# Reordering TensorE's up and down products between two uses of a PSUM bank in a fused attention and mixture-of-experts block

## The diff under test

Six reorderings, in the programs of TensorE and ScalarE; no product and no copy is added or removed.

- Block 1's choice (route) rows use bank 3 (B_KV + 1) instead of bank 0.
- Steps with f = 0 and b >= 2: one of the two up products moves ahead of the output and gate products; ScalarE takes its silu ahead of the gate.
- Step 9: the attention transpose stands between the two halves of the down product, ahead of the third qkv product.
- Step 10: the last qkv product stands behind two up products, directly ahead of the query.
- Steps with f = 2: the query goes ahead of the choice rows' transposes, and its copy ahead of their copy.
- Steps with f = 3 and b >= 2: one up product stands ahead of the query, one behind the mix logits.

```diff
--- before.py
+++ after.py
@@ -244,7 +244,7 @@
 
         def route_bank(q):
 
-            return B_D if q < LAST - 1 else B_Q
+            return (B_D, B_KV + 1)[q] if q < LAST - 1 else B_Q
 
         def mix_bank(e):
 
@@ -658,9 +658,9 @@
                 b, f = divmod(s, BT)
                 e = s - LAG
 
-                def silus(c0):
+                def silus(c0, n=2):
                     if 0 <= e < NBLK * E1:
-                        for c in range(c0, c0 + 2):
+                        for c in range(c0, c0 + n):
                             silu(e * FC + c)
 
                 def query(s):
@@ -680,9 +680,10 @@
                     if live(b - 2):
                         gwT_evac(b - 2)
                     attended(s)
+                    silus(2, 1)
                     if live(b - 1):
                         gate_evac(b - 1)
-                    silus(2)
+                    silus(3, 1)
                 if f == 1:
                     silus(0)
                     query(s)
@@ -695,17 +696,23 @@
                     silus(2)
                     if live(b + 1):
                         qkv_evac(BT * (b + 1) + 1)
+                    if b == 2:
+                        attended(s)
+                    if live(b + 1):
                         qkv_evac(BT * (b + 1) + 2)
-                    attended(s)
+                    if b != 2:
+                        attended(s)
                 if f == 2:
-                    if live(b + 1):
+                    if live(b + 1) and b != 2:
                         qkv_evac(BT * (b + 1) + 3)
                     if b >= 2 and live(b - 1):
                         xhat2(b - 1)
                     silus(0)
+                    if b == 2:
+                        qkv_evac(BT * (b + 1) + 3)
+                    query(s)
                     if live(b - 3):
                         h3T_evac(b - 3)
-                    query(s)
                     if b == 1:
                         xhat2(0)
                         attended(s)
@@ -1465,11 +1472,6 @@
                               start=(c == 0), stop=(c == FC - 1))
                 return last
 
-            def down(bank, w_, h, done, ready, count):
-                for j in range(BT):
-                    last = down_tile(bank, j, w_, h, ready, count)
-                last.then_inc(done, 1)
-
             def h3_transposes(q):
                 t0, n = GROUPS[q]
                 pe.wait_ge(h3_ready, q + 1)
@@ -1536,17 +1538,21 @@
                 b, f = divmod(s, BT)
                 e = s - LAG
 
-                def ups(c0):
+                def ups(c0, n=2):
                     if 0 <= e < NBLK * E1:
-                        for c in range(c0, c0 + 2):
+                        for c in range(c0, c0 + n):
                             up(e * FC + c)
 
-                def downs(ahead=0):
-                    k = e - 1 + ahead
+                def downs(tiles_=range(BT)):
+                    k = e - 1
                     if 0 <= k < LAST * E1:
                         bank = mix_bank(k)
-                        claim(bank, down_added, k + 1)
-                        down(bank, w2_sb[:, k % E1], hid[:, k % 2], down_ps, hid_ready, k * FC)
+                        if tiles_[0] == 0:
+                            claim(bank, down_added, k + 1)
+                        for j in tiles_:
+                            last = down_tile(bank, j, w2_sb[:, k % E1], hid[:, k % 2], hid_ready, k * FC)
+                        if tiles_[-1] == BT - 1:
+                            last.then_inc(down_ps, 1)
                     if LAST * E1 <= k < NBLK * E1:
                         last_downs(0, k)
 
@@ -1577,11 +1583,14 @@
                         warm(10, B_DN)
                     if b == 0:
                         warm(8, B_DN)
+                    if b >= 2:
+                        ups(2, 1)
                     if live(b - 1):
                         out_and_gate(b - 1)
                     if b == 1:
                         warm(6, B_DN)
-                    ups(2)
+                    if b >= 2:
+                        ups(3, 1)
                     if live(b - 2):
                         mix_bias(b - 2)
                     if live(b - 4):
@@ -1599,17 +1608,26 @@
                     ups(2)
                     if live(b + 1):
                         qkv(BT * (b + 1) + 1)
-                    downs()
+                    if b == 2:
+                        downs((0, 1))
+                        attention("a")
+                        downs((2, 3))
+                    else:
+                        downs()
                     if live(b + 1):
                         qkv(BT * (b + 1) + 2)
-                    attention("a")
+                    if b != 2:
+                        attention("a")
                 if f == 2:
-                    if live(b + 1):
+                    if live(b + 1) and b != 2:
                         qkv(BT * (b + 1) + 3)
                     ups(0)
+                    if b == 2:
+                        qkv(BT * (b + 1) + 3)
+                    attention("q")
                     if live(b - 3):
                         h3_transposes(b - 3)
-                    attention("qp")
+                    attention("p")
                     if b == 1:
                         warm(14, B_DN)
                         attention("a")
@@ -1622,10 +1640,15 @@
                     if b != 1:
                         attention("a")
                 if f == 3:
+                    if b >= 2:
+                        ups(0, 1)
                     attention("qp" if b == 1 else "q")
                     if live(b - 1):
                         mix_logits(b - 1)
-                    ups(0)
+                    if b >= 2:
+                        ups(1, 1)
+                    else:
+                        ups(0)
                     attention("a" if b == 1 else "p")
                     downs()
                     ups(2)
```

## The computation

```python
h = layernorm(x) * (1 + ca) + sa
# first half, for each sequence
x1 = h + conv3(h) @ w_pw                      # causal depthwise taps, then pointwise
q, k, v = rope(x1 @ w_qkv)                    # 16 heads of 8
q_phi, k_phi = elu(q) + 1, elu(k) + 1
attn = (q_phi . cumsum(k_phi v)) / (q_phi . cumsum(k_phi) + 1e-6)
gate = sigmoid((x1[t] - x1[t-1]) @ w_gate + b_gate)
x2 = x1 + gate * (attn @ w_o)
h2 = layernorm(x2) * ln_g + ln_b
gw = softmax(h2 @ w_moe_gate)                 # 4 experts, all are computed
ffn = sum_e gw[e] * (silu(h2 @ w1[e] + b1[e]) @ w2[e] + b2[e])
x = x + ga * (x2 + ffn)
# second half: 8 experts, top 2 with capacity 512
h3 = layernorm(x) * (1 + cb) + sb
x = x + gb * top2_moe(h3)                     # gelu experts, gathered by slot
```

## Where the time went without the edit

| | before |
|---|---|
| median of 3 runs | 336.3 us (335.2 to 336.31) |
| profiled execution: time, span | 334.98 us, 333.1 us |
| TensorE matmul (PE) busy | 285.0 us, 86% of the span |
| VectorE (DVE) busy | 222.4 us, 67% |
| ScalarE (ACT) busy | 142.0 us, 43% |
| GpSimd (POOL) busy | 123.7 us, 37% |
| PE busy from 80 to 230 us | 141.2 of 150 us |
| granted TensorE clock from 80 to 230 us | 1.00 of full speed |
| chain that ended last | PE 55%, DVE 21%, issue 8%, POOL 6%, ACT 5% |

### One profiled run, no edit

One profiled execution on the slowest core, in us unless ns is written; L12 is line 12 of the kernel. 1 busy time (PEld: TensorE's weight loads), 2 busy tenths in 40 slices (PEclk: granted clock), 3 DMA queues, 4 the chain that ended last, 5 costly groups with the idle time before them and its releaser, 6 DMA issues.

```text
span 333.1 us, 5270 instructions
## 1 busy us (share of the span) xinstructions
PE 285.0 (86%) x1786; PEld 225.6 (68%) x1786; DVE 222.4 (67%) x713; ACT 142.0 (43%) x275; POOL 123.7 (37%) x145
## 2 busy tenths in 40 slices
PE   8999879897998999988999989999637899999900
PEld 6564544464776877666877779879526789999800
DVE  4389999989689867698861944466880745556206
ACT  3374342479153665244353674663000654333200
POOL 3201671392002043113003273454768235456730
PEclk9999999999999999999999999999958799999975
DMA  7997012000300000000000001011111313211138
GB/s 241 406 387 282 0 36 92 0 0 7 122 0 2 0 3 1 1 2 0 0 2 0 3 32 34 0 35 35 48 40 50 122 48 85 92 33 47 48 134 276
DMA packets 12201, 22.88 MB, mean 69 GB/s; under 512 B 1936, under 2 KB 6416, under 8 KB 11536
## 3 DMA queue, kind: packets, MB, share of 16 engines
q1 hardware_dynamic: 8976, 16.98, 14.6%
q0 software_dynamic: 2048, 4.25, 3.9%
q10 hardware_dynamic: 1152, 1.33, 1.2%
HBM read 13.02 MB, written 9.54 MB: 68 GB/s over the span
## 4 chain that ended last, share of the span: by engine, by line
PE 55%; DVE 21%; issue 8%; POOL 6%; ACT 5%; DMA 4%; POOLq 0%; SPq 0%; DVEq 0%; ACTq 0%
PE ps L1313 51%; POOL line L422 3%; DVE qp L921 3%; DVE nd L938 2%; DMA wide<-chosen 2%; DVE kv L913 1%; DVE phi L895 1%; PE ps L1654 1%; DVE rot_b L870 1%; DVE st L782 1%; POOL phi L419 1%; ACT xm L496 1%; DMA phi<-line 1%; DVE acc L1017 1%; DMA line<-h3r,dest_i 1%
## 5 line engine op out<-in xcount | busy, mean ns | idle before, releaser
L1313 PE MATMUL ps<-w_sb,hid 128*128 128x128 f32 x448 | 52.8, 276 | 0.6 <-DVE acc L1017 0.6
L1313 PEld LDWEIGHTS ps<-w_sb,hid 128*128 128x128 f32 x448 | 51.6, 192 | 1.8 <-DVE acc L1017 0.9
L626 ACT ACTIVATE hid<-ps,s_sb 128x512 f32<-128x512 f32 x56 | 37.4, 684 | 19.2 <-PE ps L1313 18.6
L1313 PE MATMUL ps<-h2h,w1h 128*128 128x512 f32 x80 | 36.0, 450 | 1.8 <-ACT hid L626 1.5
L422 POOL DMA_INDIRECT line<-h3r,dest_i x32 | 31.5, 983 | 16.0 <-issue 8.5
L1313 PE MATMUL ps<-h2l,w1h 128*128 128x512 f32 x80 | 31.6, 395 | 0.0
L1313 PE MATMUL ps<-h2h,w1l 128*128 128x512 f32 x80 | 31.5, 394 | 0.0
L1313 PE MATMUL ps<-kv,c_sb 128*128 128x512 f32 x64 | 30.4, 598 | 1.3 <-DVE qp L921 1.3
L1313 PEld LDWEIGHTS ps<-wd_sb,hid 128*128 128x128 f32 x256 | 29.7, 192 | 0.8 <-ACT hid L297 0.2
L1313 PE MATMUL ps<-wd_sb,hid 128*128 128x128 f32 x256 | 30.0, 275 | 0.0
L921 DVE TENSOR_TENSOR qp<-ps,phi 128x1024 f32<-128x1024 f32 x16 | 19.5, 1218 | 11.9 <-PE ps L1313 11.9
(11 more groups left out here) (219 smaller groups left out, 581.0 us busy)
## 6 DMA issues: line engine op xcount, KB each, us to landing
line<-wuh SPq DMA_DIRECT2D x8, 262.0 KB, 13.7
phi<-line SPq DMA_DIRECT2D x8, 262.0 KB, 2.6
wd_sb<-in_w_down SPq DMA_DIRECT2D x1, 2048.0 KB, 12.7
chosen<-wuh SPq DMA_DIRECT2D x4, 512.0 KB, 11.4
wst<-in_w_up SPq DMA_DIRECT2D x2, 1024.0 KB, 5.0
x_sb<-in_x SPq DMA_DIRECT2D x4, 256.0 KB, 7.5
wst<-in_w SPq DMA_DIRECT2D x1, 1024.0 KB, 8.4
w_sb<-in_w SPq DMA_DIRECT2D x1, 1024.0 KB, 9.9
```

Of the source, the lines that this page charges most:

```text
L626: a_.activation(hidden(e, u % FC), ps[:, B_UP[u % 2], :], ACT.Silu, bias=s_sb[:, c:c + 1]).then_inc(hid_ready, 1)
L1313: return m.matmul(o, l, r, start=start, stop=stop)
```

## Timing with the edit

Faster: a run takes 1.1% less time than it did.

| | before | after |
|---|---|---|
| median | 336.31 us (4 runs, 335.2 to 336.36) | 331.38 us (4 runs, 330.62 to 333.3) |
| ratio of the times, 95% interval | | 0.9889 [0.9854, 0.9923] |
| span of the profiled execution | 333.1 us | 329.4 us |
| PE busy in the span | 285.0 us | 283.9 us |

The ratio applied to 336.31 us gives 332.6 us (331.4 to 333.7); in the runs beside the experiments the kernel before had a median of 335.7 us over 19 runs. The two medians of the table by themselves lie 1.5% apart, with four runs each, so the interval is the safer statement. Busy time of TensorE hardly differs, so what went is time in which it stood still.

What follows compares the result with a forecast made beforehand. Between 98 and 205 us TensorE's order of products was taken as the bound, with 7.2 us idle. Terms 1.2 + 0.5 + 0.9 - 0.6 - 0.4 = 1.6 us, taken as 1.3, gave 335.0 us, range 333.3 to 337.0.

Steps and rivals of the forecast that it cites:

- Bank of the choice rows at step 18: Step 18: the route rows' bank held back the transposes of xm by 1.29 us; 1.2 us come back.
- An up product over the waits at steps 11 and 15: Steps 11 and 15: an up product covers two waits of 0.46 us, 0.9 us gained together.
- Up product ahead of the output and gate products (f = 0): Step 16: the gate's copy, for which VectorE waits, comes 0.4 us later; step 12 has slack, step 8 counted as zero.
- The feared waits of 0.7 us ahead of the mix bias: Way to slower: at steps 8, 12 and 16 the mix bias waits 0.7 us for the gate's copy; part of 338.1 us.
- Steps 9 and 10: Gaps of 0.73 and 0.46 us go, but step 10's query waits for the last qkv product's copy: 0.6 us lost.
- Query ahead of the choice rows at step 14: Step 14: the query's copy goes ahead of the 0.58 us route rows' copy; the 0.86 us wait shrinks by about 0.5.
- Tail: The routing and scatter tail at the end may absorb some of the 1.6 us gain, so 1.3 was taken.

## Review

### Why the forecast of 335.0 us was too high

The kernel took 331.38 us where 335.0 was forecast from 336.3. The main cause of the gain is that TensorE waits less for ScalarE's copies out of PSUM: the waits put down to ScalarE from 85 to 225 us fell from 5.7 to 3.2 us. The largest single part is no reordering but the other bank for block 1's choice rows: alone on the kernel before it moved TensorE 1.46 us ahead and the time to 334.1 us (ratio 0.9964 [0.9941, 0.9988]); with only this part taken out of the change the time was 333.5 us (ratio to before 0.995 [0.9929, 0.997]). All changed steps together moved TensorE ahead by 3.1 us where 1.6 had been summed. The Trainium skill, "Perfetto Trace Analysis", section "Matmuls", says that independent matmul groups should rotate through different PSUM banks, so that the evacuation of one overlaps the products of the next; the 1.46 us agree.

The direction and the places were right. The step that failed is the pricing: idle times, recorded ends and recorded durations were added up, where the time from the start of one product to the start of the next counts. So the sizes of nearly all terms were off, and to the same side. These lines of TensorE's timeline in the kernel before show it:

```profile
88.25 0.27 PE L1390 MATMUL ps<-c_sb,att 128*128 128x128 f32 x1
88.89 1.12 PE L1313 MATMUL ps<-attT,proj_sb 128*128 128x512 f32 x2 [0.37 <-ACT attT L578]
...
117.14 0.27 PE L1390 MATMUL ps<-c_sb,att 128*128 128x128 f32 x1
117.87 0.30 PE L1363 MATMUL ps<-c_sb,phi 128*128 128x128 f32 x1 [0.46 <-ACT attT L578]
...
194.58 0.60 PE L1478 MATMUL ps<-c_sb,h3r 128*128 128x128 f32 x4
```

The lead is again how much earlier than in the kernel before TensorE starts the same product.

- **Bank of the choice rows at step 18: 1.2 us forecast, 1.46 us measured.** The forecast took the recorded end of the products before (195.2 us) as the time from which the engine is free. From the start of the choice rows' transposes to that of the next transposes it was 1.89 us before (194.58 to 196.47 us) and 0.43 us after.
- **An up product over the waits at steps 11 and 15: 0.9 us forecast, 0.70 and 0.52 us measured.** With this part alone undone TensorE lost 1.24 us, and the one run took 333.66 us. The forecast added the two idle times of 0.46 us that the trace shows. In the trace of the kernel before, the transpose of step 11 starts at 117.14 us and the query that waits for its copy at 117.87; after the change the product behind that transpose starts 0.03 us after it. So the wait held TensorE for 0.70 us. The recorded 0.27 us of a transpose is not time in which it blocks the next one. The Trainium skill, "TensorE: Matmul & The Clock Gate", section "Step-by-step: what each phase is for", states that the drain of one matmul overlaps the fill of the next; the trace agrees, with starts 0.03 us apart behind a record of 0.27 us. At step 15 it was less only in this profile, where 1.08 us passed from the query to the next up product; in two runs that keep this part, with the bank put back or steps 9 and 10 put back, 0.93 us passed there and step 15 gained 0.69 and 0.68 us. What made the difference is not known.
- **Up product ahead of the output and gate products (f = 0): -0.4 us forecast at step 16 and zero at steps 8 and 12; -0.05, +0.24 and 0.00 us measured.** It is the same misreading if the 0.4 us are, as the sizes suggest, the 0.78 us for which an up product holds the engine less the idle time of 0.37 us. The products of step 8 stood 0.64 us apart from start to start (88.25 to 88.89 us), where 0.02 us suffice when nothing waits (87.83 to 87.85 us after the change). The path at step 16 was as forecast: TensorE waits there for VectorE, which waits for the gate's copy, but that copy came only 0.07 us later than the lead of 2.10 us that TensorE had there. At step 8 the same exchange was a gain, since TensorE meets no wait for VectorE behind it until 129 us. At step 12 TensorE was 0.3 us further ahead at the mix bias and gave it back at the next query, where its wait for VectorE grew from 0.92 to 1.16 us. The feared waits of 0.7 us ahead of the mix bias show as 0.17 and 0.18 us and cost 0.35 us from start to start (90.80 to 91.38 us at step 8, where 0.23 us suffice).
- **Steps 9 and 10: -0.6 us forecast, -0.27 us measured.** The mechanism was right: two waits of 0.73 and 0.46 us went, and the query waited 1.83 us for a copy that stands behind xm and two silus. Its price was too high. The forecast added the recorded durations of 1.64 and 1.25 us, but on ScalarE the silus start 1.54 us after xm and the copy 1.14 us after the silus; that is 0.21 of the 0.33 us missed. The query started only 0.31 us earlier than before with a lead of 0.67 us. With steps 9 and 10 alone put back to their old order the loss was gone: the lead was 0.51 us ahead of them and 0.50 us behind.
- **Query ahead of the choice rows at step 14: 0.5 us forecast, 0.47 us measured.** The wait for the query's copy fell from 0.86 to 0.48 us. The other 0.1 us is luck: the query now also covers a wait of 0.20 us for VectorE ahead of the choice rows, which the forecast did not name.
- **Tail: 0.3 us taken off without a number for it, nothing lost.** TensorE's lead was 3.50 us behind the last changed step and 3.53 us at the last choice rows.

Term by term the misses are 0.26 (bank), 0.32 (steps 11 and 15), 0.35 and 0.24 (steps 16 and 8), 0.33 (steps 9 and 10), -0.03 (step 14) and 0.3 (tail), together about 1.8 us: from the 1.3 us forecast to the 3.1 us of the traces. With 3.1 us the forecast would have been 333.2 us, still 1.8 us over the measured median. This rest is not shown to be the change's own work: 0.43 us of the lead in the profile was there ahead of the first changed product, another 0.44 us came behind the last choice rows, where runs differ by more than that for no known reason, and the median of the kernel before was 335.7 us in the 19 later runs. What remains beyond these is open.

### What to carry to other kernels

Price a wait of TensorE by the gap from the start of the last product to the start of the next, less what the same pair takes when nothing waits; the idle time that the profile shows behind a short product is too small (0.46 shown, 0.70 us real). When a product is moved over a wait, look up where the copy it then meets stands in the other engine's program: the reordering of steps 9 and 10 covered two waits and lost 0.3 us, because the copy stood behind xm and two silus. A bank that two independent chains share can cost more than the order of the products: here one line that gave the choice rows a free bank brought 1.46 us, the largest of the reorderings 1.2 us over two steps.

### What the runs showed of the hardware

The first 36 products of the kernel, which nothing of the change touches, took 6.51 us before, 6.08 us after, and 6.34 to 7.03 us in the four experiments. That alone moves two profiles of equal work against each other: at step 8, ahead of the first changed product, they lie up to 0.84 us apart (0.43 us ahead of the kernel before to 0.41 us behind it). So a part of a few tenths is better read from leads that have the start taken off than from two spans. Behind the last choice rows the spans differed once more: with the bank alone TensorE was 1.11 us ahead there, and the last product only 0.39 us (312.36 and 311.97 us); with the whole change it was 3.53 us ahead there and 3.97 us at the last product (308.39 us). What made it so was not tried.
